# Four joints of a twelve-layer perceiver kernel: the order of reductions, products and copies between its long loops

## The chip, the core and the metric

The program runs on one core of one Trainium2 chip. The metric is the device time of one execution in microseconds (us); the figure for a kernel is the median of several runs. The engines of a core have their own instruction queues: TensorE (PE) does matrix products, with a queue of its own for loading weights in the rows (PEld), VectorE (DVE) element work and reductions, ScalarE (ACT) functions and copies, GpSimd (POOL) element work, and SyncE (SP) issues most transfers. They meet at semaphores, and at the end of each block of the program at a barrier of all engines.

## The reference, cut to what matters

128 tokens of width 256 go through four layers; each layer is an attention to 12544 context rows, a mixer, and a feed-forward part, each added to the tokens. The change touches the first layer's attention to the context and the third layer's:

```python
x = x + _L0_xattn_ref(ctx_1024, _layernorm(x), ...)
...
x = x + _L1_attn_ref(_layernorm(x), ...)
x = x + _L1_ffn_ref(_layernorm(x), ...)
x = x + _L2_xattn_ref(_layernorm(x), ctx_1024, ctx_1024, ...)

# L0: 8 heads of 64, keys rotated by position
sim = jnp.einsum('bhid,bhjd->bhij', q, k)
attn = jax.nn.softmax(sim, axis=-1)
out = jnp.einsum('bhij,bhjd->bhid', attn, v)
return out.reshape(b, m, INNER) @ Wo

# L2: 8 heads of 128, linear in the keys
f_q, f_k, f_v = proj(q), proj(k), proj(v)    # layer_norm(t, ln_g, ln_b) @ w_in.T
feat_corr = einsum('hnd,hne->hde', q_centered, q_centered) / 128
decorr_score = norm(feat_corr off the diagonal) / (D * D)
decorr_scale = exp(-5.0 * decorr_score)
feats = concatenate([q_global, k_global])    # means over the rows
h1 = maximum(layer_norm(feats @ wp_w1.T + wp_b1, ...), 0.0)
weights = softmax(h1 @ wp_w2.T + wp_b2)      # cw, vw, ww per head
mixed = cw * cosine_sim + vw * cosine_sim * decorr_scale + ww * outer(q_ratio, k_ratio)
return (mixed @ f_v) heads together @ w_out.T + b_out
```

## The kernel before, in words

Tokens lie on the 128 partitions. The context is worked in chunks of 896 rows (7 tiles of 128), 14 chunks in all. The program is a row of blocks; inside a block each engine's instructions stand in the order in which they are written, and a wait on a semaphore holds up all that is queued behind it on that engine.

**Maxima to first attention.** `rotated_keys` (from L531) projects and rotates all keys and keeps, per query and head, the running maximum of the scores: ACT copies scores to `near` (L715), DVE folds them into `running` (L656). After the last fold it reduces `running[0]` and `running[1]` to `top` (L689) and takes the maximum with `seed` (L692). Barrier. `attend` (from L931) then begins: DVE fills `zl`, `sums`, `zr` (L1026 to L1032), spreads `top` to `top_wide` (L1035), and copies PE's result to `tops` (L1038). PE clears the output bank `O` with a product of zeros (L1151), turns `top_wide` by 16 products (L1219, two records for each instruction of this type), and waits for `tops`. Then come the values of tile 0 (`values`, L1159), the scores of tile 0 (`scores`, L1176), the values of tile 1, and the loop, which begins with the scores of tile 1. Scores go alternately to two banks; the turned maxima lie in the second, the scores of tile 0 in the first. In the loop the weights are multiplied with the values by `weigh` (L1209), eight products for a tile, alternately to the lower and the upper 64 partitions of `O`.

**First layer's totals.** `sums` holds, for 8 heads, the exponentials summed over tiles but not over partitions. At the end of `l0_xattn` (from L2225) two products with a 128x128 matrix of ones (L2262) sum over partitions into two banks, DVE takes the reciprocal of both banks (L2247), multiplies the two partition halves of `O` (L2251) to `oT`, PE multiplies with the output weights `wo` (L2268), and DVE adds the result to the tokens. The weights `wo` are loaded at the start of that block.

**Third layer's bias and mean.** `FoldedKeys` (from L3267) prepares the third layer's projection inside the second layer's mixer `l1_attn`: POOL spreads the norm's offset `b` and factor `g` over 128 columns (`spread`), PE multiplies both with the weights `w` (`tensor`, L3316: 8 instructions, 16 records, into four banks), and ACT copies the two results to `bias` (L3323) and `mean` (L3324). All rows of each result are equal. In PE's queue these products stand between the mixer's last product (L3158) and the transposition of its gated output (L154 with tile `l1a_pt`); DVE's last addition (L3108) ends the mixer's tail.

**Third layer's last chain.** At the end of `l2_xattn` (from L2284) DVE squares and sums the correlations (`corr`, L2477 to L2480), copies half of the key matrix (L2486; ACT copies the other half, L2562), PE turns its blocks (L2663), and sums the correlations over partitions (L2667), ACT takes the root (L2565); then PE makes `h1` (L2672) and the weights product `G` (L2680) in parts, between which the small steps of the mixing weights lie (h1's norm and softmax on DVE, L2498 to L2515). After it PE does the shift rows (L2699), the spread mixing weights (`mix`, L2702), the first half of the weighted product (L2687), the transposition of `cb` (L2706), the second half, and the shift product (L2709). DVE copies the shift rows (L2519) and `mix` (L2521), makes `cb` and `ca`, adds eight heads to the tokens (L2533) and at last the shift product (L2535).

## Time and profile before

| what | us |
|---|---|
| median of 3 runs | 2651.54 (2651.46 to 2656.86) |
| the profiled execution's own time | 2653.88 |
| span of its profile | 2652.1 |
| PE busy | 2331.8 (88%) |
| DVE busy | 1843.2 (70%) |
| ACT busy | 1177.9 (44%) |
| POOL busy | 543.1 (20%) |

The profile is one execution. A row of the timeline gives the start in us from the span's start, the busy time, the engine, the line, the operation, what is written and read, how often it was merged, and in brackets how long the engine stood idle before it and who ended that. Instructions in 32-bit type appear on PE as two records each. The time lies a little outside the span because the span goes from the first to the last instruction.

### The profile page before, as it was taken

The page shows a single profiled execution, that of the slowest core. Times are in us where ns is not written, and L with a number is a line of the kernel's source. Part 1 is how long each engine was busy: PE and PEld are TensorE (multiplying, and loading weights), DVE is VectorE, ACT ScalarE, POOL GpSimd, SP SyncE. Part 2 cuts the span into 40 slices and gives each one's busy share as a digit, 9 for nine tenths or more (in the row PEclk, how much of TensorE's full clock was granted, in tenths as well). Part 3 has the DMA queues.
Part 4 walks back from the last instruction along what each step waited for, and adds up shares of the span by engine and source line. Part 5 has one row for each costly group of instructions (what it writes and reads, how often), then busy time and mean ns, then how long its engine had stood idle before and what let it go on. Part 6 is the DMA issues. An engine that isn't in the chain of part 4 may idle for free. (4 is left out here: it accounts for less than half of the span.)

```text
span 2652.1 us, 57497 instructions
## 1 busy us (share of the span) xinstructions
PE 2331.8 (88%) x21936; PEld 1438.8 (54%) x21938; DVE 1843.2 (70%) x2837; ACT 1177.9 (44%) x1962; POOL 543.1 (20%) x300
## 2 busy tenths in 40 slices
PE   2999979999994869999997999999997459999978
PEld 1444435666662845666665745555555325555548
DVE  6788877888886346667634288888886767777721
ACT  1455553333333326777772333333332315555552
POOL 0566640000000030000001055555662010000000
PEclk7999999999997978999997999999998659999989
DMA  7666765565554367776644422222211167667645
GB/s 250 206 221 222 227 214 145 167 190 164 172 167 172 125 161 192 167 168 150 164 98 144 158 98 97 97 97 97 95 57 43 64 134 159 149 156 164 145 122 178
DMA packets 245680, 397.63 MB, mean 150 GB/s; under 512 B 28905, under 2 KB 210288, under 8 KB 245396
## 3 DMA queue, kind: packets, MB, share of 16 engines
q1 hardware_dynamic: 239860, 393.90, 52.1%
q8 instruction: 124, 2.03, 0.3%
q10 hardware_dynamic: 5664, 1.44, 0.2%
q14 instruction: 32, 0.26, 0.0%
HBM read 316.44 MB, written 78.06 MB: 149 GB/s over the span
## 5 line engine op out<-in xcount | busy, mean ns | idle before, releaser
L1581 DVE CUSTOM_DVE_ANT_0 l3x_junk<-l3x_pm,l3x_mrow,l3x_top 128x896 bf16<-128x896 f32 x224 | 246.1, 1148 | 89.1 <-PE l3x_pm L1737 88.6
L1665 ACT ACTIVATE l1x_prob<-l1x_ring,mask_col 128x512 f32<-128x512 f32 x392 | 247.8, 684 | 117.2 <-PE l1x_ring L1757 116.2
L1668 ACT ACTIVATE l3x_prob<-l3x_ring 128x512 f32<-128x512 f32 x392 | 213.1, 595 | 161.9 <-PE l3x_ring L1761 161.9
L1115 ACT ACTIVATE l0x_att_pt<-l0x_att_pt 128x1024 f32<-128x1024 f32 x99 | 104.7, 1057 | 261.9 <-DVE l0x_att_pt L1050 261.9
L2719 POOL TENSOR_TENSOR l2x_gk<-l2x_f,first_vin 128x1024 f32<-128x1024 f32 x98 | 184.3, 1916 | 160.1 <-DVEq L2460 160.1
L1159 PE MATMUL l0x_att_pv<-l0x_wv,l0x_att_vin 128*128 128x512 f32 x392 | 194.5, 619 | 1.3 <-DVE l0x_att_tops L1038 1.3
L2592 PE MATMUL l2x_kf<-l2w_w,l2x_nin 128*128 128x512 f32 x392 | 172.1, 599 | 4.6 <-DVE l2x_f L2434 4.1
L2592 PE MATMUL l2x_kf<-l2w_w,l2w_first 128*128 128x512 f32 x392 | 170.2, 594 | 0.0
L2434 DVE SCALAR_TENSOR_TENSOR l2x_f<-l2x_kf,l2x_rs,l2w_bias 128x1024 f32<-128x1024 f32 x98 | 125.8, 1284 | 59.3 <-PE l2x_kf L2592 47.1
L1581 DVE CUSTOM_DVE_ANT_0 l1x_junk<-l1x_pm,l1x_mrow,l1x_top 128x896 bf16<-128x896 f32 x112 | 123.7, 1148 | 57.3 <-PE l1x_pm L1737 57.3
L1581 DVE CUSTOM_DVE_ANT_0 l1x_junk<-l1x_pm,first_mrow,l1x_top 128x896 bf16<-128x896 f32 x112 | 123.4, 1148 | 50.4 <-PE l1x_pm L1737 50.4
L1761 PE MATMUL l3x_ring<-l3x_ident,l3x_mtile 128*128 128x512 bf16 x392 | 151.1, 386 | 0.0
L2637 PE MATMUL l2x_M<-l2x_gk,l2x_f 128*64 128x130 f32 x1568 | 134.3, 275 | 4.4 <-PE l2x_kf L2592 4.4
L1050 DVE TENSOR_TENSOR l0x_att_pt<-l0x_att_ps,l0x_att_tops 128x1024 f32<-128x1024 f32 x99 | 121.1, 1223 | 17.7 <-PE l0x_att_ps L1176 16.5
L2592 PEld LDWEIGHTS l2x_kf<-l2w_w,l2x_nin 128*128 128x128 f32 x392 | 74.5, 192 | 97.6 <-issue 90.4
L1804 PE MATMUL l1x_O<-l1x_prob,l1x_v 128*17 128x128 f32 x3136 | 124.5, 277 | 1.1 <-ACT l1x_prob L1665 0.6
L1804 PE MATMUL l3x_O<-l3x_prob,l3x_v 128*17 128x128 f32 x3136 | 124.5, 277 | 0.2 <-ACT l3x_prob L1668 0.2
L1209 PEld LDWEIGHTS l0x_O<-l0x_att_pt,l0x_att_v 128*64 128x64 f32 x1568 | 83.6, 136 | 75.4 <-issue 72.8
L2592 PEld LDWEIGHTS l2x_kf<-l2w_w,l2w_first 128*128 128x128 f32 x392 | 74.0, 190 | 90.7 <-issue 88.3
L2438 DVE TENSOR_REDUCE first_vin<-l2x_f 128x8 f32<-128x1024 f32 x98 | 119.6, 1220 | 3.4
L1057 DVE TENSOR_TENSOR l0x_sums<-l0x_sums,l0x_att_pt 128x1024 f32<-128x1024 f32 x99 | 120.4, 1216 | 1.8 <-ACT l0x_att_pt L1115 1.1
L742 PE MATMUL l0x_max_pb<-l0x_max_xin,l0x_wk 128*128 128x448 f32 x224 | 97.7, 559 | 25.3 <-DVE l0x_max_xin L630 24.7
(730 smaller groups left out, 4934.5 us busy)
## 6 DMA issues: line engine op xcount, KB each, us to landing
first_kt<-scratch_KS SPq DMA_DIRECT2D x84, 448.0 KB, 9.3
scratch_KT<-l0x_max_kf SPq DMA_DIRECT2D x28, 896.0 KB, 5.6
l0x_att_kt<-scratch_KT SPq DMA_DIRECT2D x56, 448.0 KB, 7.1
scratch_KS<-l0x_side_kp SPq DMA_DIRECT2D x14, 1344.0 KB, 13.6
l1x_kt<-scratch_KS SPq DMA_DIRECT2D x42, 448.0 KB, 9.2
scratch_KS<-first_kt SPq DMA_DIRECT2D x14, 1344.0 KB, 5.9
l3x_kt<-scratch_KS SPq DMA_DIRECT2D x42, 448.0 KB, 9.2
l0fw_w<-L_ffn_exp_w SPq DMA_DIRECT2D x16, 1024.0 KB, 7.7
```

The lines of the kernel that those rows point to most:

```text
L1050: dve.tensor_tensor(pt[u][:, :, :], psc[u][:, :, :].rearrange("p a (b q) -> p (a b) q", q=P), tops[:, :, :], ALU.subtract).then_inc(sem(f" ...
L1057: dve.tensor_tensor(sums[:, :, :], sums[:, :, :], pt[u][:, :, :], ALU.add).then_inc(sem(f"summed{u}"), 1)
L1159: last = pe.matmul(pv[vb][:, 0:heads * vd], vin[b][:, d, s * P:(s + 1) * P], w_v[:, d, :], start=(d == 0), stop=(d == DC - 1))
L1581: dve.tensor_tensor_reduce(junk[x % 2][:, :, :], pm[x % 2][:, :, 0:SPLIT], mrow[b][:, :].rearrange("p (s k) -> p s k", s=2), 1.0, top[1 - ...
L1665: ins = act.activation(into, scores, ACT.Exp, bias=R.mask_col[:, bass.ds(m * TILES + n // 4, 1)])
L1668: ins = act.activation(into, scores, ACT.Exp)
L1761: last = pe.matmul(bank[:, :].rearrange("p (k q) -> p k q", q=P), self.mtile[b][:, t * P:(t + 1) * P], R.ident16[:, :].unsqueeze(1).broadc ...
L1804: last = pe.matmul(O[32 * k:32 * k + 17, n % 4 * P:(n % 4 + 1) * P], v[b][:, n // 4, 4 * (n % 4) + k, :], pt[n % 4][:, k, :], start=False, ...
L2434: dve.scalar_tensor_tensor(f[b][:, t, :], pf[u][:, :, :].rearrange("p a n -> p (a n)"), rs[:, at:at + 1], bias[:, :], ALU.mult, ALU.add).t ...
L2592: last = pe.matmul(pf[u][:, n, :], nin[b][:, c, t * P:(t + 1) * P], w[:, c, n * BANK:(n + 1) * BANK], start=(c == 0), stop=(c == DC - 1))
L2637: last = pe.matmul(pM[64 * g:64 * g + 64, pair // 2, upper(pair)], f[b][:, t, h * HD:h * HD + HALF], gk[b][:, t, h, :], start=False, stop= ...
L2719: pool.tensor_tensor(gk[b][:, t, :, 0:HD], f[b][:, t, :].rearrange("p (h d) -> p h d", h=H), ks[b][:, 2, t, :].unsqueeze(2).broadcast_to([ ...
```

## The change

Four stretches are reordered or merged; the computation stays the same.

- In `rotated_keys` the reduction of `running[0]` (`top_of(0)`) stands between the last fold of the first half and the last fold of the second half; the reduction of `running[1]` follows the latter. In `attend` DVE spreads `top` first and fills the three tiles after it; PE turns `top_wide` first, then does the values and scores of tile 0 and the values of tile 1, then the clearing product (`clear`), and waits for `tops` only then.
- The first layer's totals come from two products with 64 columns of ones, one into the lower and one into the upper 64 partitions of a single bank, so that one reciprocal and one multiply of 128x512 do.
- The spread matrix `bb` holds the offset in its first 64 columns and the factor in its last 64; one product of 4 instructions gives the bias in the lower 64 partitions and the mean in the upper 64, and ACT copies each half to both partition halves: four copies of 64x1024.
- In the third layer's tail the sum of the squared correlations (DVE) comes after the shift matrix, its product over partitions (PE) after the matrix is whole and into another bank, its root (ACT) after the root of h1's norm. On PE both halves of the weighted product, `mix` and the transposition of `cb` come before the shift rows; on DVE the copy of the shift rows comes after the eight additions.

The diff, cut to its changed lines (left margins shortened; `...` marks unchanged lines left out, line numbers are those before):

```diff
@@ -670,10 @@
+def top_of(p):
+    after(dve, sem(f"folded{p}"), 2 * steps + 1 + p)
+    dve.tensor_reduce(top[:, HEADS * p:HEADS * (p + 1)], running[p][:, :, :], AX.X, ALU.max).then_inc(
+        S.sem("top"), 1)
...
+    top_of(0)
...
+    top_of(1)
@@ -684,10 @@
-for p in range(2):
-    after(dve, sem(f"folded{p}"), 2 * steps + 1 + p)
-    dve.tensor_reduce(top[:, HEADS * p:HEADS * (p + 1)], running[p][:, :, :], AX.X, ALU.max).then_inc(
-        S.sem("top"), 1)
@@ -1023,6 @@
+if wide:
+    dve.tensor_copy(top_wide[:, :, :], top[:, :].unsqueeze(2).broadcast_to([P, heads, P])).then_inc(
+        S.sem("top_wide"), 1)
@@ -1032,8 @@
-dve.tensor_copy(top_wide[:, :, :], top[:, :].unsqueeze(2).broadcast_to([P, heads, P])).then_inc(
-    S.sem("top_wide"), 1)
@@ -1144,11 @@
-pe.wait_ge(S.sem("constants"), 1)
...
-pe.matmul(O[:, :], zl[:, :], zr[:, :], start=True, stop=True)
+def clear():
+    pe.wait_ge(S.sem("constants"), 1)
+    pe.matmul(O[:, :], zl[:, :], zr[:, :], start=True, stop=True)
@@ -1219,7 @@
-pe.wait_ge(S.sem("tops"), 1)
@@ -1246,6 @@
+clear()
+if wide:
+    pe.wait_ge(S.sem("tops"), 1)
@@ -2227,10 @@
-rec = sb("rec", [P, H, P])
+rec = sb("rec", [P, KC, P])
...
-pr = [mem.enter_context(nc.psum_tensor(f"l0x_pr{n}", [P, BANK], F32)) for n in range(2)]
+pr = mem.enter_context(nc.psum_tensor("l0x_pr", [P, BANK], F32))
@@ -2243,24 @@
-for n in range(2):
-    link(dve.reciprocal(rec[:, 4 * n:4 * n + 4, :], pr[n][:, :].rearrange("p (h q) -> p h q", h=4)))
-for g in range(2):
-    rows = slice(64 * g, 64 * g + 64)
-    last = dve.tensor_tensor(oT[rows, :, :], O[rows, :].rearrange("p (s q) -> p s q", s=KC),
-                             rec[rows, 4 * g:4 * g + 4, :], ALU.mult)
-    link(last)
-dve.sem_inc(S.sem("oT"), 1)
+link(dve.reciprocal(rec[:, :, :], pr[:, :].rearrange("p (s q) -> p s q", s=KC)))
+dve.tensor_tensor(oT[:, :, :], O[:, :].rearrange("p (s q) -> p s q", s=KC), rec[:, :, :],
+                  ALU.mult).then_inc(S.sem("oT"), 1)
...
-for n in range(2):
-    last = pe.matmul(pr[n][:, :], ones[:, :],
-                     sums[:, 4 * n:4 * n + 4, :].rearrange("p h q -> p (h q)"), start=True, stop=True)
+for g in range(2):
+    last = pe.matmul(pr[64 * g:64 * g + 64, :], ones[:, 0:64],
+                     sums[:, 4 * g:4 * g + 4, :].rearrange("p h q -> p (h q)"), start=True, stop=True)
@@ -2328,7 @@
-shift_rows, shift_out = pc[0:H, 0:DIM], pc[:, DIM:2 * DIM]
+shift_rows, shift_out, corr_out = pc[0:H, 0:DIM], pc[:, DIM:2 * DIM], pc[:, 0:H]
@@ -2476,8 @@
-link(dve.tensor_tensor(corr, corr, corr, ALU.mult))
-dve.tensor_reduce(cs[:, :], corr, AX.X, ALU.add).then_inc(S.sem("corr_sq"), 1)
+dve.tensor_tensor(corr, corr, corr, ALU.mult).then_inc(S.sem("corr_off"), 1)
@@ -2490,6 @@
+dve.wait_ge(S.sem("corr_off"), 1)
+dve.tensor_reduce(cs[:, :], corr, AX.X, ALU.add).then_inc(S.sem("corr_sq"), 1)
@@ -2515,8 @@
-dve.wait_ge(S.sem("shift_rows"), 1)
-link(dve.tensor_copy(rows[:, :], shift_rows))
@@ -2531,6 @@
+dve.wait_ge(S.sem("shift_rows"), 1)
+dve.tensor_copy(rows[:, :], shift_rows).then_inc(S.sem("rows"), 1)
@@ -2561,10 @@
+norm_scalar(act, S, "h", nw3, rows=H)
...
-act.activation(dec[:, :], pt[:, 0:H], ACT.Sqrt).then_inc(S.sem("corr_root"), 1)
+act.activation(dec[:, :], corr_out, ACT.Sqrt).then_inc(S.sem("corr_root"), 1)
...
-norm_scalar(act, S, "h", nw3, rows=H)
@@ -2663,9 @@
-pe.wait_ge(S.sem("corr_sq"), 1)
-pe.matmul(pt[:, 0:H], ones[:, :], cs[:, :], start=True, stop=True).then_inc(S.sem("corr_total"), 1)
-pe.wait_ge(S.sem("corr_root"), 1)
@@ -2673,6 @@
+pe.wait_ge(S.sem("corr_sq"), 1)
+pe.matmul(corr_out, ones[:, :], cs[:, :], start=True, stop=True).then_inc(S.sem("corr_total"), 1)
@@ -2694,18 @@
+weighted(0)
+pe.wait_ge(S.sem("dw"), 1)
+pe.matmul(mix_out, ones[0:H, :], dw[:, :, :].rearrange("p h k -> p (h k)"),
+          start=True, stop=True).then_inc(S.sem("mix"), 1)
+weighted(1)
+pe.wait_ge(S.sem("cb"), 1)
+pe.transpose(cb_rows, cb[:, :], R.ident[:, :]).then_inc(S.sem("cb_turned"), 1)
...
+pe.wait_ge(S.sem("corr_root"), 1)
...
-pe.wait_ge(S.sem("dw"), 1)
-pe.matmul(mix_out, ones[0:H, :], dw[:, :, :].rearrange("p h k -> p (h k)"),
-          start=True, stop=True).then_inc(S.sem("mix"), 1)
-weighted(0)
-pe.wait_ge(S.sem("cb"), 1)
-pe.transpose(cb_rows, cb[:, :], R.ident[:, :]).then_inc(S.sem("cb_turned"), 1)
-weighted(1)
...
+pe.wait_ge(S.sem("rows"), 1)
@@ -3121,7 @@
-R.folded.scalar(act, pa)
+R.folded.scalar(act, pa[:, 0:2, :])
@@ -3158,7 @@
-R.folded.tensor(pe, pa)
+R.folded.tensor(pe, pa[:, 0:2, :])
@@ -3271,7 @@
-self.mean, self.gb = room[:, 0:self.W], room[:, self.W:self.W + DIM].rearrange("p (c t) -> p c t", c=DC)
+self.mean = room[:, 0:self.W]
@@ -3291,8 @@
-pool.tensor_copy(self.bb[:, :, :], self.b[:, :].unsqueeze(2).broadcast_to([P, DC, P])).then_inc(S.sem("bb"), 1)
-pool.tensor_scalar(self.gb, self.g[:, :].unsqueeze(2).broadcast_to([P, DC, P]), 1.0 / DIM, None,
+n = P // 2
+pool.tensor_copy(self.bb[:, :, 0:n], self.b[:, :].unsqueeze(2).broadcast_to([P, DC, n])).then_inc(S.sem("bb"), 1)
+pool.tensor_scalar(self.bb[:, :, n:P], self.g[:, :].unsqueeze(2).broadcast_to([P, DC, n]), 1.0 / DIM, None,
@@ -3310,18 @@
-for k, spread in enumerate((self.bb, self.gb)):
-    for n in range(2):
-        for c in range(DC):
-            last = pe.matmul(banks[:, 2 * k + n, :], spread[:, c, :], self.w[:, c, n * BANK:(n + 1) * BANK],
-                             start=(c == 0), stop=(c == DC - 1))
+for n in range(2):
+    for c in range(DC):
+        last = pe.matmul(banks[:, n, :], self.bb[:, c, :], self.w[:, c, n * BANK:(n + 1) * BANK],
+                         start=(c == 0), stop=(c == DC - 1))
...
-act.activation(self.bias[:, :], banks[:, 0:2, :].rearrange("p a n -> p (a n)"), ACT.Copy)
-act.activation(self.mean, banks[:, 2:4, :].rearrange("p a n -> p (a n)"), ACT.Copy).then_inc(S.sem("bias"), 1)
+halves = slice(0, P // 2), slice(P // 2, P)
+for to, have in ((self.bias, halves[0]), (self.mean, halves[1])):
+    for rows in halves:
+        last = act.activation(to[rows, :], banks[have, :, :].rearrange("p a n -> p (a n)"), ACT.Copy)
+last.then_inc(S.sem("bias"), 1)
```

## Rows read from the trace of the kernel before

**Rows 1.** DVE timeline, first joint (start, busy us, engine, line, operation)
```profile
392.12 1.09 DVE L656 TENSOR_TENSOR l0x_max_running<-l0x_max_running,l0x_max_near 128x1792 bf16<-128x1792 bf16 x1 [1.76 <-ACT l0x_max_near L715]
393.13 3.94 DVE L689 TENSOR_REDUCE l0x_top<-l0x_max_running 128x4 f32<-128x1792 bf16 x2
...
397.86 0.17 DVE L1026 MEMSET l0x_att_zl<- 128x128 f32 x1 [0.59 <-PEq L568]
...
399.67 0.69 DVE L1035 COPY l0x_att_top_wide<-l0x_top 128x1024 f32<-128x1024 f32 x1
```

**Rows 2.** Timeline of PE at the first joint
```profile
399.69 2.07 PE L1151 MATMUL l0x_O<-l0x_att_zr,l0x_att_zl 128*128 128x512 f32 x2 [9.38 <-DVE l0x_att_zr L1032]
401.56 3.10 PE L1219 MATMUL l0x_att_ps<-ident,l0x_att_top_wide 128*128 128x128 f32 x16
405.98 1.98 PE L1159 MATMUL l0x_att_pv<-l0x_wv,l0x_att_vin 128*128 128x512 f32 x4 [1.32 <-DVE l0x_att_tops L1038]
...
410.90 1.16 PE L1176 MATMUL l0x_att_ps<-l0x_q,l0x_att_kt 64*128 64x128 f32 x16
```

**Rows 3.** Waits in the first attention's loop, 412 to 815 (total, times, longest)
```profile
PE l0x_att_ps L1176 <- PE l0x_O L1209: 5.1, 14, 0.7
```

**Rows 4.** Timeline of the loop's end and the second joint
```profile
808.15 1.09 PE L1209 MATMUL l0x_O<-l0x_att_pt,l0x_att_v 128*64 128x128 f32 x16 [2.29 <-ACT l0x_att_pt L1115]
...
816.18 3.78 PE L2262 MATMUL l0x_pr<-l0x_sums,l0x_ones 128*128 128x512 f32 x4 [1.77 <-DVE l0x_ones L2244]
...
820.00 6.75 DVE L2247 RECIPROCAL l0x_rec<-l0x_pr 128x512 f32<-128x512 f32 x2 [3.87 <-PE l0x_pr L2262]
826.79 1.41 DVE L2251 TENSOR_TENSOR l0x_oT<-l0x_O,l0x_rec 64x512 f32<-64x512 f32 x2
```

**Rows 5.** DMA issues around the second joint (size each, median us to landing)
```profile
l0x_wo<-L_xattn_Wo SPq DMA_DIRECT2D x1, 512.0 KB, 3.9
```

**Rows 6.** Timeline of the third joint, all engines
```profile
1427.34 5.68 PE L3316 MATMUL l1a_pa<-l2w_w,l2w_bb 128*128 128x512 f32 x8
...
1432.23 0.42 DVE L3105 TENSOR_TENSOR l1a_xn<-l1a_xn,l1a_g 128x256 f32<-128x256 f32 x1
...
1436.49 1.02 ACT L3323 ACTIVATE l2w_bias<-l1a_pa 128x1024 f32<-128x1024 f32 x1 [5.96 <-PE l1a_pa L3316]
...
1438.43 0.42 DVE L3108 TENSOR_TENSOR tokens<-tokens,l1a_po 128x256 f32<-128x256 f32 x1 [1.29 <-PE l1a_po L3165]
```

**Rows 7.** Stretches: length, busy PE, PEld, DVE, ACT, POOL; PEclk, DMA share, GB/s
```profile
402.00:404.00 2.00, 2.00 (x11) 2.00 (x11) 0.00 (x0) 0.00 (x0) 0.00 (x0) 0.51 1.02 213
...
1430.00:1432.00 2.00, 2.00 (x5) 0.87 (x4) 1.58 (x6) 0.21 (x1) 0.00 (x0) 0.66 0.02 7
2021.00:2023.00 2.00, 2.00 (x8) 1.22 (x7) 0.44 (x3) 1.24 (x3) 0.00 (x0) 0.78 0.00 0
```

**Rows 8.** Timeline of DVE at the fourth joint
```profile
2012.23 1.22 DVE L2480 TENSOR_REDUCE l2x_cs<-first_vin 128x8 f32<-128x1024 f32 x1
...
2022.31 0.17 DVE L2505 COPY l2x_h1T<-l2x_pt 128x8 f32<-128x8 f32 x1 [1.00 <-PE l2x_pt L2692]
...
2034.88 0.42 DVE L2535 TENSOR_TENSOR tokens<-tokens,l2x_C 128x256 f32<-128x256 f32 x1
```

**Rows 9.** Timeline of PE at the fourth joint
```profile
2017.48 1.02 PE L2672 MATMUL l2x_pt<-l2x_wp,l2x_gT 128*8 128x128 f32 x4 [0.27 <-ACT l2x_dec L2565]
2018.43 3.68 PE L2680 MATMUL l2x_kf<-l2x_f,l2x_Msb 128*128 128x256 f32 x8
...
2024.45 3.62 PE L2699 MATMUL l2x_C<-l2x_f,l2x_shift 128*8 128x256 f32 x16
...
2028.33 2.00 PE L2687 MATMUL l2x_M<-l2x_f 128*128 128x256 f32 x8
...
2032.09 0.69 PE L2709 MATMUL l2x_C<-l2x_rows,l2x_cbT 8*128 8x256 f32 x2
```

**Rows 10.** Timeline of ACT at the fourth joint
```profile
2011.77 2.05 ACT L2562 ACTIVATE l2x_Msb<-l2x_M 64x130 f32<-64x130 f32 x8 [3.86 <-PE l2x_M L2642]
```

## The prediction

> **What bounds the kernel now.** I read the trace joint by joint, because the change touches only four short stretches between long loops: the ordered instructions of each stretch show who waits for whom, the waits of the loop behind it show whether a head start survives, and the granted clock of the stretch shows at which speed TensorE (PE) runs there. The share of busy time over the whole span says nothing about these stretches.
>
> At the first joint (maxima to first attention) one engine works while the others stand: VectorE (DVE) waits 1.76 us for the last copy of scores, folds, then reduces both halves in 3.94 us [rows 1]. After the barrier it fills three tiles before it spreads the maxima, and PE opens with the clearing product, spreads the maxima (3.10 us) and then stands 1.32 us for their copy [rows 2]. The loop behind it is PE's: its scores waited 5.1 us in all, and for PE's own weighing [rows 3]. So time won before the loop is kept to its end. At the second joint the path is PE 3.78, DVE 6.75 for two reciprocals, DVE 1.41 for two half multiplies [rows 4]. At the third, DVE has its gated rows ready at 1432.65, but the transposition stands in PE's queue behind 16 records of the folding products, the first eight of which took 5.68 us [rows 6]. At the fourth, PE's small product for h1 waits for ScalarE's (ACT's) root [rows 9], and DVE waits for PE and not PE for DVE in the h1 chain (1.00 us idle) [rows 8].
>
> **First joint.** The first half's reduction, 1.97 us by [rows 1] (3.94 for two), goes into DVE's wait of 1.76 us. It has a wait for its own fold ahead of it (0.1 us, my estimate from the few hundredths between neighbouring rows there). So the second fold, which is queued behind it, starts 0.2 to 0.3 late, and of 1.97 some 1.65 are won. Nobody else ends later: ACT's last copy is what the fold waits for, and the storing queue's last issues lie before that.
>
> In the attention block PE now starts behind the spreading copy alone: 397.86 + 0.69 = 398.6 instead of 399.69 [rows 1, 2], 1.1 us earlier; the three memsets lie beside PE's spreading. PE then runs spreading, values, scores, values, clearing without a gap: the copy of the maxima (DVE) lies beside values and scores, which use another bank. If that cover were gone, the 1.32 us would come back. The clock decides the rest. It rose at 403.96 (a mean of 0.51 in 402 to 404), 4.3 us after PE began [rows 7]. Clearing took 2.07 us for two records at the lower level (1.2 GHz); at the higher one four such records take 1.98 [rows 2], so clearing moved behind costs about 1.0. In exchange the first values product moves partly into the slow part. With the clock 4.3 us after PE's start again, I add from PE's start: spreading 3.25, values 2.35 (0.95 us of it slow), scores 1.1, values 1.9, clearing 0.95: 9.55 instead of 11.2 (399.69 to 410.90), so 1.65 + 1.1 = 2.75 won. With the clock 6.2 us after PE began, as it came at the fourth joint (below), 1.9. I take 2.3, between the two. **First joint: 1.65 + 2.3 = 3.95**, bounds 3.2 to 4.5.
>
> **Second joint.** One reciprocal of 128x512 instead of two: 3.37 won. One multiply over 128 rows instead of two over 64: a row's time goes by its 512 columns (64x512 took 0.70, and 128x256 took 0.42 at the end of the fourth joint [rows 4, 8]), so 0.70 won. The totals become two products of 64 columns that write different partition halves. In the loop such products overlap: 16 records of 128 columns, in pairs on alternate halves, took 1.09 us [rows 4], where four full-width records of 512 columns take 1.98 [rows 2], thus 16 of 128 also 1.98. Here each product is two records, in program order; only the second record of the first can run beside the first of the second: three steps in place of four, 0.9 of 3.78. Bounds: 0 with no overlap, 1.9 with full overlap. The Trainium skill, "TensorEngine Tiling (Array Packing)", section Theoretical Speedup, gives up to two times for a stationary side of 64 or less. By it the totals would fall to half and the end to 2639.0 instead of 2640.0; I stay with the order of the records. The next PE step needs the output weights: issued with the block, landed after a median 3.9 us [rows 5], by about 820; the product will start near 823. That load doesn't become late. PE is idle some 4 us instead of 8, so that product may keep the higher clock (up to 1.8 us more); I count nothing. **Second joint: 3.37 + 0.70 + 0.9 = 5.0**, bounds 4.1 to 7.7.
>
> **Third joint.** Half the folding records go. The first eight end at 1427.34 + 5.68 = 1433.0, the transposition follows at once (gated rows ready at 1432.65), and DVE's last addition, which came 2.4 us after the folding (1436.45 to 1438.85 [rows 6]), would end at 1435.4: 3.4 earlier. But ACT's two copies of 128x1024 (1.02 us [rows 6]) become four of 64x1024. No such row exists; the nearest are 128x1024 and 64x130 at 0.26 [rows 10], eight in 2.05. 0.26 for an eighth of the columns is far over an eighth of 1.02, so there is a fixed part, and nothing in either says that half the rows cost less. I take 1.02 each: ACT ends at 1433.06 + 4.08 = 1437.1, after DVE, and the block with it. 1438.85 − 1437.1 = 1.7. **ACT is what is late next.** If half the rows cost half, 3.4. The clock rose at 1431.4 (mean 0.66 in 1430 to 1432), 4.1 us after folding began [rows 7]; 6.2 us after it, eight records at the lower level (3.78 for four [rows 4]) would take up to 7 and the gain would be 0.3. **Third joint: 1.5**, bounds 0.3 to 3.4. GpSimd's smaller fills lay off the path.
>
> **Fourth joint.** DVE's reduction of 1.22 us [rows 8] leaves the place ahead of the matrix copies, for the stretch in which DVE waits for PE's turning (0.6 of it sticks out). PE's turning comes 1.1 earlier, the product for the norm no longer stands ahead of h1, nor does ACT's root: h1 comes 1.9 earlier. The first half of the weights product (3.68 us at the lower clock [rows 9]) needs DVE's copy behind the reduction and the norm product (0.6) behind that, so it starts only 0.9 earlier; DVE's h1 chain, 1.6 earlier, stays covered by it. ACT's wait for the total now stands behind the h1 root; queued behind it are the exponential and the copies of the weights product, which it clears before they are needed. Then PE's order: the shift rows (3.62 us [rows 9]) leave the place ahead of the mix, the second half of the weighted product (2.0, the row of the first half) moves ahead of cb's transposition, so DVE's eight additions start some 1.5 earlier. But the rows' copy (0.4), the last product (0.69) and two hand-overs now stand behind the additions, where the product lay under them: 1.2 back. Net of the reorder 0.3, with the head start of 0.85: 1.1. DVE's new waits for shift rows hold up the last addition alone; PE ends shift rows near the sixth addition, so they are covered by under 1 us; beyond that each us costs one. The clock rose at 2021.9 (mean 0.78 in 2021 to 2023), 6.2 us after PE's first step of the chain and 4.4 after h1 [rows 7, 9]; at the early end the first half of weights is shortened to 2.2 won, at the late end nothing is. The next stage issues all its loads at its own start, so they move along. **Fourth joint: 1.1**, bounds 0 to 2.2.
>
> **Sum.** 3.95 + 5.0 + 1.5 + 1.1 = 11.55. The profiled execution took 2653.88 with a span of 2652.10; it lies 2.3 above the median of the three runs, 2651.54, and would become 2642.3 with a span of 2640.6. For the median: 2651.54 − 11.5 = 2640.0.
>
> **Rivals.** (B) *The clock comes late at three joints* as at the fourth now: 3.2 + 4.5 + 0.3 + 0 = 8.0, so 2643.5. For it: rises came anywhere from 4.1 to 6.2 us after PE began [rows 7]. Against: all at once. (C) *Half-height copies cost half, or the clock comes early*: third joint 3.4 and second 6.5 with first 4.0 and fourth 1.5 gives 15.4: 2636.1. For it: a short PE pause at joint two. Against: nothing shows ACT cheaper by rows. (D) *The runs fall on the upper level* of the three of before (2656.86, 5.4 above the median) together with late clocks: 2643.5 + 5.4 = 2648.9; the upper level alone gives 2645.4. (E) *Slower*: PE's opening of the attention is never granted the higher clock. Each us at the lower level costs half a us of PE's loop; from 23 us on it eats all 11.5, and with 26 us the time is 2653. Against it: PE got its clock in a run with a gap of 1.32 us [rows 2, 7], and the new run has none. *It doesn't do what it says* can be only at the totals (no overlap): 0.9 lost, 2640.9, within the forecast.
>
> **How the numbers follow.** Forecast 0.60, B 0.15, C 0.12, D 0.10, E 0.03. Range 2634.5 to 2645.5: the sums of bounds are 7.6 (2643.9) and 17.8, which asks for every upper end at once; 17 gives 2634.5, and the upper level alone gives 2645.4. Within 0.2% (5.3 us, about what a measurement of this kernel tells from no change) lies D; faster are the forecast, B and C: 0.87.
>
> **What would show it.** One reduction before the last fold, and the reductions' end 1.65 us sooner relative to ACT's last copy; from the attention's first DVE instruction to the second scores 10.3 to 11.2 us instead of 13.0; one reciprocal, and totals in some 2.9 us; four ACT copies of 1.02 us as the last work of the third joint; the last addition of the fourth joint waiting for PE. It would be wrong if the loop behind joint one began to wait for DMA, if the half-height copies were shorter, or if the shift rows ended after the additions.

## The result and the profile after

The changed kernel takes 2643.59 us in the median of 8 runs (2642.38 to 2645.01), the kernel before 2651.62 beside it (8 runs): 8.03 us less, a ratio of 0.9967 with a 95% interval of 0.9956 to 0.9977. The forecast was 11.55 less. The profiled execution after took 2645.01 with a span of 2643.2, against 2653.88 and 2652.10.

The four joints, each from one fixed point to another in both traces (differences of start times; in joint 1 from the end of the last copy). The first norm of a stage is VectorE's first instruction of the layer norm there (`BATCH_NORM_STATS2` on the tokens); a scaled key tile is one `l2x_f` that VectorE makes from the product `l2x_kf`:

| stretch | before | after | won | forecast |
|---|---|---|---|---|
| 1: end of the last copy of scores to second scores product | 18.81 | 15.29 | 3.52 | 3.95 |
| 2: memset of ones to the last addition | 16.17 | 10.18 | 5.99 | 5.0 |
| 3: first norm of its stage to that of the next | 36.43 | 34.81 | 1.62 | 1.5 |
| 4: `corr` times `off` to the next stage's first norm | 26.50 | 24.49 | 2.01 | 1.1 |
| third layer's attention: first norm to the 29th scaled key tile | 139.64 | 144.29 | −4.65 | 0 |

The joints won 13.1 us, more than forecast. The last row gives 4.65 back, in a stretch that the diff doesn't touch. The rest of the span comes to another 0.4 won, from pieces of both signs: 1.7 won in the fourth layer's attention and 1.1 in the stage behind joint 3, 0.95 lost in the last stage, and smaller ones. In all the span is 8.9 shorter in these two executions.

One trace is one execution, and the granted clock meets a joint otherwise in each. In the traces taken for the experiments below, where a joint's code is as before or as changed and nothing is added at it, joint 1 takes 18.4 to 19.0 before (6 traces) and 13.9 to 15.3 after (5), joint 3 36.3 to 36.5 (6) and 34.6 to 34.8 (6), joint 4 25.4 to 26.5 (6, in the mean 26.1) and 24.5 to 25.9 (8, in the mean 25.0). The means differ by 4.4 in joint 1 and by 1.1 in joint 4, so the 3.52 of the one is small for it and the 2.01 of the other large.

**Joint 1.** VectorE's timeline of the kernel after (start, busy us, engine, line, operation):

```profile
389.35 1.09 DVE L656 TENSOR_TENSOR l0x_max_running<-l0x_max_running,l0x_max_near 128x1792 bf16<-128x1792 bf16 x1 [3.69 <-ACT l0x_max_near L718]
390.47 2.02 DVE L675 TENSOR_REDUCE l0x_top<-l0x_max_running 128x4 f32<-128x1792 bf16 x1
392.41 1.08 DVE L656 TENSOR_TENSOR l0x_max_running<-l0x_max_running,l0x_max_near 128x1792 bf16<-128x1792 bf16 x1
393.53 2.02 DVE L675 TENSOR_REDUCE l0x_top<-l0x_max_running 128x4 f32<-128x1792 bf16 x1
...
396.29 0.69 DVE L1030 COPY l0x_att_top_wide<-l0x_top 128x1024 f32<-128x1024 f32 x1 [0.54 <-PEq L568]
```

One of the two reductions of [rows 1] now lies ahead of the last fold (392.41). TensorE's timeline of the same kernel:

```profile
397.03 3.79 PE L1224 MATMUL l0x_att_ps<-ident,l0x_att_top_wide 128*128 128x128 f32 x16 [6.63 <-DVE l0x_att_top_wide L1030]
400.61 3.06 PE L1164 MATMUL l0x_att_pv<-l0x_wv,l0x_att_vin 128*128 128x512 f32 x4
403.60 1.16 PE L1181 MATMUL l0x_att_ps<-l0x_q,l0x_att_kt 64*128 64x128 f32 x16
404.69 1.98 PE L1164 MATMUL l0x_att_pv<-l0x_wv,l0x_att_vin 128*128 128x512 f32 x4
406.51 1.02 PE L1156 MATMUL l0x_O<-l0x_att_zr,l0x_att_zl 128*128 128x512 f32 x2
```

The wait of 1.32 us of [rows 2] is gone and the clearing product costs 1.02 instead of 2.07. The spreading takes 3.79, not 3.10: the clock rose at 402.96, 5.9 us after TensorE began (a mean of 0.76 in the stretch of [rows 7]):

```profile
402.00:404.00 2.00, 2.00 (x9) 0.74 (x9) 0.62 (x3) 0.00 (x0) 0.00 (x0) 0.76 1.06 219
```

**Joint 2.** Timeline of the kernel after, for [rows 4]:

```profile
813.04 1.97 PE L2263 MATMUL l0x_pr<-l0x_sums,l0x_ones 128*64 128x512 f32 x4 [0.61 <-DVE l0x_ones L2251]
815.06 3.36 DVE L2253 RECIPROCAL l0x_rec<-l0x_pr 128x512 f32<-128x512 f32 x1 [2.08 <-PE l0x_pr L2263]
818.45 0.69 DVE L2254 TENSOR_TENSOR l0x_oT<-l0x_O,l0x_rec 128x512 f32<-128x512 f32 x1
...
822.99 0.42 DVE L2257 TENSOR_TENSOR tokens<-tokens,l0x_py 128x256 f32<-128x256 f32 x1 [3.85 <-PE l0x_py L2269]
```

The totals take 1.97 us where they took 3.78; the reciprocal and the multiply are halved.

**Joint 3.** Timeline of the kernel after, for [rows 6]:

```profile
1419.19 5.84 PE L3319 MATMUL l1a_pa<-l2w_w,l2w_bb 128*128 128x512 f32 x8
...
1424.07 0.42 DVE L3108 TENSOR_TENSOR l1a_xn<-l1a_xn,l1a_g 128x256 f32<-128x256 f32 x1
...
1425.07 2.04 ACT L3329 ACTIVATE l2w_bias<-l1a_pa 64x1024 f32<-64x1024 f32 x2 [2.69 <-PE l1a_pa L3319]
...
1427.00 0.42 DVE L3111 TENSOR_TENSOR tokens<-tokens,l1a_po 128x256 f32<-128x256 f32 x1 [1.29 <-PE l1a_po L3168]
1427.12 2.05 ACT L3329 ACTIVATE first_vin<-l1a_pa 64x1024 f32<-64x1024 f32 x2
```

ScalarE's four copies end last, at 1429.17, 1.75 us behind VectorE's addition.

**Joint 4.** VectorE's timeline of the kernel after, for [rows 8]:

```profile
2008.74 1.21 DVE L2494 TENSOR_REDUCE l2x_cs<-first_vin 128x8 f32<-128x1024 f32 x1
...
2025.51 0.41 DVE L2535 COPY l2x_rows<-l2x_C 8x256 f32<-8x256 f32 x1
2026.78 0.42 DVE L2537 TENSOR_TENSOR tokens<-tokens,l2x_C 128x256 f32<-128x256 f32 x1 [0.85 <-PE l2x_C L2712]
```

and TensorE's, for [rows 9]:

```profile
2011.19 3.38 PE L2681 MATMUL l2x_kf<-l2x_f,l2x_Msb 128*128 128x256 f32 x8
...
2020.99 3.62 PE L2708 MATMUL l2x_C<-l2x_f,l2x_shift 128*8 128x256 f32 x16
2026.07 0.67 PE L2712 MATMUL l2x_C<-l2x_rows,l2x_cbT 8*128 8x256 f32 x2 [1.46 <-DVE l2x_rows L2535]
```

The shift rows end at 2024.6, before the additions do (2025.5), so they are covered; the last addition waits for TensorE.

**Where time is given back.** Stretches of the kernel before from the first norm of the third layer's attention on (length, busy PE, PEld, DVE, ACT, POOL; granted clock, DMA share, GB/s):

```profile
1514.90:1516.90 2.00, 1.64 (x4) 0.87 (x5) 1.59 (x8) 0.67 (x2) 0.00 (x0) 1.00 0.29 77
1516.90:1518.90 2.00, 2.00 (x6) 0.90 (x5) 1.47 (x7) 0.20 (x1) 0.00 (x0) 1.00 0.33 60
...
1554.90:1558.90 4.00, 4.00 (x8) 1.74 (x7) 3.30 (x4) 2.07 (x3) 4.00 (x3) 0.65 0.00 0
```

and the same stretches of the kernel after:

```profile
1504.20:1506.20 2.00, 1.69 (x3) 0.78 (x4) 1.59 (x8) 0.62 (x2) 0.00 (x0) 0.82 0.29 77
1506.20:1508.20 2.00, 2.00 (x4) 0.90 (x3) 1.46 (x8) 0.20 (x1) 0.00 (x0) 0.50 0.47 76
...
1544.20:1548.20 4.00, 4.00 (x5) 1.78 (x6) 3.97 (x4) 3.45 (x4) 4.00 (x3) 0.50 0.00 0
```

TensorE waits 3.31 us at the head of that stage in both kernels. Before, it then works at the upper level; after, the clock falls 1.27 us behind the first norm. Some 39 us behind the norm it falls in both kernels, and stays down longer after (0.50 over the whole third stretch, against 0.65). TensorE's timelines there, before:

```profile
1515.26 1.96 PE L2650 MATMUL l2x_M<-first_mrow 128*128 128x512 f32 x4 [3.31 <-DVE l2x_gk L2414]
1517.05 3.60 PE L2592 MATMUL l2x_kf<-l2w_w,l2w_first 128*128 128x512 f32 x8
```

and after:

```profile
1504.51 2.80 PE L2652 MATMUL l2x_M<-first_mrow 128*128 128x512 f32 x4 [3.31 <-DVE l2x_gk L2415]
1507.11 4.49 PE L2594 MATMUL l2x_kf<-l2w_w,l2w_first 128*128 128x512 f32 x8
```

The same twelve records take 1.7 us longer (2.80 + 4.49 against 1.96 + 3.60); 2.95 more are lost up to the 29th tile.

### The profile page after: what moved, and what is told of

It is laid out like the page before. It is cut to its first block and busy times, and to the rows that moved or that the text cites. A ratio compares the mean times of both kernels' runs of the same rounds, so it can differ in the third digit from the quotient of the medians.

```text
span 2643.2 us, 57482 instructions
## 1 busy us (share of the span) xinstructions
PE 2330.3 (88%) x21928; PEld 1438.6 (54%) x21930; DVE 1838.9 (70%) x2835; ACT 1179.8 (45%) x1964; POOL 542.7 (21%) x300
## 5 line engine op out<-in xcount | busy, mean ns | idle before, releaser
L1054 DVE TENSOR_TENSOR l0x_att_pt<-l0x_att_ps,l0x_att_tops 128x1024 f32<-128x1024 f32 x99 | 121.0, 1222 | 19.4 <-PE l0x_att_ps L1181 18.4
L745 PE MATMUL l0x_max_pb<-l0x_max_xin,l0x_wk 128*128 128x448 f32 x224 | 97.6, 559 | 26.1 <-DVE l0x_max_xin L630 25.6
```

The source lines that it names most:

```text
L1054: dve.tensor_tensor(pt[u][:, :, :], psc[u][:, :, :].rearrange("p a (b q) -> p (a b) q", q=P), tops[:, :, :], ALU.subtract).then_inc(sem(f" ...
```

## The experiments

With each kernel the kernel before was timed again beside it, and I compare differences from that time, not times. Theory A: the joints' gains simply add up to the end. Theory B: later stretches give part of them back, by the clock.

**Each joint alone** (four kernels, each with the hunks of one joint on the kernel before; before: 2652.76, 33 runs).

```diff
+                    top_of(0)
                     fold(1, 2 * number(b, i) + 2, number(b, i) + 2)
+                    top_of(1)
...
+                    dve.tensor_copy(top_wide[:, :, :], ...
...
+                clear()
```


> The first joint alone (maxima to first attention). In the changed kernel's profile this stretch gave 3.4 to 3.5 us, and the four stretches together some 13 us by their rows, while the median moved by 8.0. Theory A (each stretch keeps what its rows show, the rest of the loss belongs to the one profiled execution): 2651.6 - 3.5 = 2648.1. Theory B (a shifted or shortened stretch makes stretches behind it slower, in every execution): the stretch itself shows 3.4 again, the time moves by 1.5 to 2.5 only. The clock decides the opening: 6 us from PE's start to the higher level gave 1.9 of it, 4.3 us would give 2.7.


```diff
+                        last = pe.matmul(pr[64 * g:64 * g + 64, :], ones[:, 0:64],
...
+                    link(dve.reciprocal(rec[:, :, :], pr[:, :].rearrange("p (s q) -> p s q", s=KC)))
```


> The second joint alone (totals in one reciprocal). Its stretch from the first totals product to the last addition took 15.95 us before and 9.95 in the changed kernel. Theory A: 6.0 less in this kernel, 2645.6. Theory B: the stretch shows 6.0, the time 3.5 to 5. My prediction's order of records (three steps) would show totals of 2.9 us here; full overlap 2.0.


```diff
+                last = pe.matmul(banks[:, n, :], self.bb[:, c, :], self.w[:, c, n * BANK:(n + 1) * BANK],
...
+            for rows in halves:
+                last = act.activation(to[rows, :], banks[have, :, :].rearrange("p a n -> p (a n)"), ACT.Copy)
```


> The third joint alone (bias and mean in one product). Theory A: 1.6 less, 2650.0, with four copies of ACT of 1.02 us as the last work of the mixer. Theory B: 1.6 in the stretch, and anything from 0 to 3 in the time, as the third layer's loop behind it begins at another moment of the clock.


```diff
+                    dve.tensor_reduce(cs[:, :], corr, AX.X, ALU.add).then_inc(S.sem("corr_sq"), 1)
...
+                    weighted(1)
...
+                    pe.wait_ge(S.sem("rows"), 1)
```


> The fourth joint alone (third layer's last chain). Its stretch from the squaring of the correlations to the last addition took 23.9 us before and 21.9 in the changed kernel. Theory A: 2.0 less, 2649.6; predicted were 1.1. Theory B: under 1 less, as the third layer's loop ahead of it, whose instructions lie in the same block, starts otherwise.

| alone | median (11 runs each) | change | ratio, interval | its joint in its profile | norm to 29th tile |
|---|---|---|---|---|---|
| joint 1 | 2650.92 | −1.84 | 0.9994 (0.9985 to 1.0003) | −4.92 | 139.66 |
| joint 2 | 2648.91 | −3.85 | 0.9987 (0.9978 to 0.9996) | −5.97 | 144.03 |
| joint 3 | 2652.57 | −0.19 | 0.9998 (0.9989 to 1.0007) | −1.77 | 144.09 |
| joint 4 | 2651.61 | −1.15 | 0.9995 (0.9986 to 1.0004) | −1.31 | 139.66 |

The changes sum to −7.0, near the whole change and far from the joints' own 14: B. Two of the kernels show the longer opening of the third layer, two don't. Joint 3 alone brings nothing measurable: it wins 1.8 and its opening costs 4.45. By its trace the stage behind the joint won another 1.27, and the last chain of the third layer, whose code it leaves alone, took 1.1 less, so the two don't simply add up to a loss. (In joint 1's profile the clock rose 2.8 us after TensorE began at its opening, where it took 5.9 in the changed kernel, so its 4.92 is the upper end.) Only joint 2's interval leaves out no change at all, so single sizes are not settled here.

**Is it the clock?** Needless products at the head of the third layer's attention, into a bank cleared right behind them, in the changed kernel and in the kernel before (the kernel before beside them: 2652.88, 21 runs).

```diff
+                    for n in range(9):
+                        pe.matmul(pM[:, 0, 0:P], R.ident[:, :], R.ident[:, :], start=True, stop=True)
                     folded.wait_all(pe)
```


> The changed kernel with nine needless products (identity by identity, overwritten by the products that clear the bank) put at the head of TensorE's work in the third layer's attention, where it idles 3.31 us until VectorE's constants are there. Theory B (the third layer's opening gives back up to 4.4 us because the granted clock falls after that pause): no stretch at 0.5 within 10 us of that point, the time from the stage's first norm to its 29th scaled key tile is 139.6 and not 144.3, and the median falls by 1.5 to 4 us. Rival C (the loss there is instruction fetch or transfers, or a matter of each execution): the stretch stays at 143 to 144 in the profile, the median within 0.7 us of the changed kernel.

> The kernel before with the same nine products at the same place. Theory B (the earlier arrival brought the fall of the clock there, which the profile of before does not have): no gain, within 0.7 us of before. Rival C2 (whether the clock falls there is drawn anew in each execution, in the kernel before too): the same gain as in the changed kernel, 1 to 3 us.

In the changed kernel: 2639.84 (5 runs), ratio 0.9951 (0.9937 to 0.9964), 13.0 below before, 5.0 more than the change alone and over the 1.5 to 4 that I expected. In the kernel before: 2653.76 (11 runs), ratio 1.0002 (0.9993 to 1.0011), 0.9 slower than without, which is no measurable change. TensorE's timeline of the changed kernel with them:

```profile
1501.26 2.25 PE L2650 MATMUL l2x_M<-ident 128*128 128x128 f32 x18 [2.19 <-PEq L79]
1503.34 1.88 PE L2654 MATMUL l2x_M<-first_mrow 128*128 128x512 f32 x4
1505.06 3.60 PE L2594 MATMUL l2x_kf<-l2w_w,l2w_first 128*128 128x512 f32 x8
```

Eighteen records, as a product is two, hold the first tile up by 0.88 in both kernels. In the changed one the clock stays up, and norm to 29th tile takes 140.30: 3.99 less than without. In the kernel before, the same products only cost (140.53 against 139.64). So the loss is the clock's, and the changed kernel has it where the kernel before hasn't.

**What brings the fall?** Products behind TensorE's last one of the stage before, which put off the next stage's beginning (before: 2651.98, 21 runs):

```diff
                 X.output(pe, E - 1, hT[(E - 1) % 2], py[:, 0:DIM], whole=False)
+                for n in range(8):
+                    pe.matmul(ph[0][:, 0, 0:P], R.ident[:, :], R.ident[:, :], start=True, stop=True)
```


> The kernel before with eight needless products (0.117 us each at the upper level, 0.94 us) behind TensorE's last product of the second layer's last stage, where VectorE's last addition covers 0.45 us of them: the third layer's attention begins about 0.5 us later, and nothing else is changed. Theory D (the fall of the clock there goes by the moment of arrival alone: the first norm comes 56.26 us after the clock's last fall upstream in the kernel before, which stays up, and 56.3 to 56.9 us after it in every traced kernel that fell): the clock falls about 1.2 us after the first norm, norm to 29th scaled tile takes 144 instead of 139.6, and the kernel takes 4 to 5.5 us more than before. Rival E (the changed code brings the fall, by its instructions or transfers): 0.5 us more.

> The changed kernel with 24 of the same products at the same place: 2.81 us, 0.45 of them covered, so the third layer's attention begins about 2.4 us later. Theory D (moment of arrival): that much later the opening meets the clock as the kernel before does, the clock does not fall, norm to 29th tile takes 139.6 instead of 144.3, and the kernel is 1 to 2.5 us faster than the changed one although TensorE does more. Rival E (the changed code): 2.4 us slower than the changed kernel, 2646.

Kernel before with eight: 2655.88 (11 runs), 3.9 slower, ratio 1.0014 (1.0004 to 1.0023). I had counted a product as one record; it is two, so the stage began 1.32 later, not 0.5. The rest is the fall, which now comes in this kernel too. Its stretches:

```profile
1516.10:1518.10 2.00, 1.68 (x2) 0.71 (x3) 1.59 (x8) 0.63 (x2) 0.00 (x0) 0.61 0.28 76
1518.10:1520.10 2.00, 2.00 (x4) 0.92 (x3) 1.46 (x8) 0.20 (x1) 0.00 (x0) 0.53 0.56 57
```

and TensorE's timeline, with a pause that is even shorter than the 3.31 us of the kernel before:

```profile
1511.62 1.95 PE L3426 MATMUL l1f_ph<-ident 128*128 128x128 f32 x16
1516.42 3.63 PE L2650 MATMUL l2x_M<-first_mrow 128*128 128x512 f32 x4 [2.85 <-DVE l2x_gk L2414]
```

Norm to 29th tile takes 142.04: 1.32 + 2.40 = 3.7 of the 3.9. None of the change's hunks is in this kernel, so they are not needed for the fall (against E).

Changed kernel with 24: 2646.70 (11 runs), 5.3 below before where the changed kernel is 8.0 below. The stage began 4.76 later, not 2.4, for the same reason, so it missed the moment at which it was aimed, and the clock fell 0.26 ahead of the norm. That fall was cheaper (141.87, 2.4 less than 144.29). E's time (2646) was met by 4.8 of delay less 2.4, not by its mechanism; D's sign was missed. That a delay alone can gain is not shown.

All profiles together, worked out from the trace's record of the granted clock: how long behind the clock's last fall upstream the third layer's first norm comes, and what happened.

| kernel | norm behind last fall upstream | clock at the opening | norm to 29th tile |
|---|---|---|---|
| before; joint 1; joint 4 | 56.26; 56.24; 56.27 | stays up | 139.64 to 139.66 |
| joint 2 alone | 56.32 | falls | 144.03 |
| split copies; after; joint 3 | 56.56; 56.75; 56.81 | falls | 144.55; 144.29; 144.09 |
| products at joint 1, two kinds | 56.83; 56.84 | falls | 143.06; 142.44 |
| before + 8 late | 57.58 | falls | 142.04 |
| after + 24 late | 61.69 | falls | 141.87 |
| filled head: before; together; after | 56.27; 56.54; 56.85 | stays up | 140.30 to 140.53 |

The two ends of one such distance, in the stretch of the kernel before in which the clock fell last (0.84 over 1 us is a fall at 1458.69, and the norm is at 1514.95):

```profile
1458.00:1459.00 1.00, 0.00 (x0) 0.00 (x0) 0.58 (x1) 1.00 (x5) 0.00 (x0) 0.84 0.00 0
```

Two readings. In these executions the kernel before stood beside the brink: 56.27 stays up, 56.32 falls. And with joint 1's gain, far upstream, that distance differs by 0.03 and with joint 2's by 0.06, no more than between two executions of the same code up to there (56.75 in the changed kernel, 56.85 with its head filled); what moves it by more are edits close ahead of it (joint 3 by 0.5, the delays). The Trainium skill, "TensorE: Matmul & The Clock Gate", section What's actually happening, says that the gate's measuring does not start anew with a kernel, so the moment of a change goes by where the work lands; the table agrees for the fall. Joint 2's kernel lies so close to the brink that its executions may differ: its profiled one was its slowest (2652.16 against a median of 2648.91). I take that for the reason of its small gain; the others have no trace, so it is not shown.

**Joint 3's last work.** One of ScalarE's four copies moved to VectorE, into its wait of 1.29 us.

```diff
+        dve.wait_ge(S.sem("bias"), 1)
+        dve.tensor_copy(self.mean[rows, :], banks[rows, :, :].rearrange("p a n -> p (a n)")).then_inc(S.sem("bias"), 1)
```


> The changed kernel with one of joint 3's four ScalarE copies (1.02 us each, one behind the other, the last ending 1.75 us after VectorE's last addition) given to VectorE, into its 1.3 us wait for the product ahead of that addition. Theory A (ScalarE's fourth copy is what is late at the end of that stage): the stage ends 0.7 to 1.0 us earlier and the kernel takes 2642.6 to 2642.9. Rival (the stage's end is set elsewhere, or the addition is held up by the copy as long as ScalarE is relieved): within 0.3 us of the changed kernel.

Measured: 2644.62 (5 runs), ratio 0.9966 (0.9952 to 0.9979), 8.3 below before: no difference from the changed kernel, where A expected up to 1.0. Its timeline:

```profile
1422.48 1.02 ACT L3328 ACTIVATE first_vin<-l1a_pa 64x1024 f32<-64x1024 f32 x1 [2.52 <-PE l1a_pa L3320]
...
1423.53 2.04 ACT L3331 ACTIVATE l2w_bias<-l1a_pa 64x1024 f32<-64x1024 f32 x2
1423.60 1.23 DVE L3337 COPY first_vin<-l1a_pa 64x1024 f32<-64x1024 f32 x1 [0.48 <-ACT first_vin L3328]
1424.86 0.42 DVE L3112 TENSOR_TENSOR tokens<-tokens,l1a_po 128x256 f32<-128x256 f32 x1
```

The joint is 1.11 shorter (33.70), so ScalarE was what was late there; the next stage takes 0.65 more (75.12 against 74.47), and the opening still falls. In the next stage 0.4 of the 0.65 lies in TensorE's first 64 records of 128x128, which take 9.49 instead of 9.08 us: the clock rose there 8.3 us behind the stage's first norm instead of 7.5.

**Joint 1's opening.** Products while TensorE waits for the maxima: first at the head of the attention's block, then behind the last product of the stage of the maxima.

```diff
+                    for n in range(24):
+                        pe.matmul(O[:, 0:P], R.ident[:, :], R.ident[:, :], start=True, stop=True)
                     pe.wait_ge(S.sem("top_wide"), 1)
```


> The changed kernel with 24 needless products (identity by identity, into the bank that is cleared later) at the head of TensorE's work in the first attention, in the 6.6 us in which it waits for the widened maxima. Theory B (the opening goes at half clock because TensorE has been idle, and the granted clock rose 6 us after its work began): the clock is at 1.0 by about 399 instead of 403, the products of the opening take 2.0 instead of 3.8 us and the median falls by 2 to 4 us. Rival (the clock does not follow these products, or they end later than the maxima): no gain, or up to 2 us slower.

Measured: 2647.44 (11 runs), ratio 0.9978 (0.9969 to 0.9987), 5.4 below before, so 2.6 slower than the changed kernel, and last copy to second scores takes 19.35. TensorE's timeline:

```profile
396.50 7.56 PE L1223 MATMUL l0x_O<-ident 128*128 128x128 f32 x48 [6.27 <-PEq L568]
403.89 1.95 PE L1226 MATMUL l0x_att_ps<-ident,l0x_att_top_wide 128*128 128x128 f32 x16
```

The block begins for TensorE only when VectorE has ended the stage, so all 48 records stand in the way; the spreading does drop from 3.79 to 1.95.

```diff
                 run_ahead(pe, steps, prepare, both, score_all)
+                after(pe, sem("k1_read"), 2 * DC * steps)
+                for n in range(23):
+                    pe.matmul(p1[:, 0:P], R.ident[:, :], R.ident[:, :], start=True, stop=True)
```


> The changed kernel with 23 needless products behind TensorE's last product of the stage of the maxima (they end the stage and not the attention, whose block begins only when every engine has ended the stage), from 390.4 to about 395.8, beside VectorE's reductions. Theory B (the opening goes at the lower level because TensorE has been idle): the clock is up by about 400 instead of 403, the 16 products of the opening or those behind them run at the upper level, and the kernel takes 1 to 3 us less than the changed one. Rival (the products hold up the end of the stage, or the rise comes no earlier): no gain, or 0.5 us slower.

Measured: 2642.50 (5 runs), ratio 0.9963 (0.9949 to 0.9976), 9.5 below before: 1.4 more than the changed kernel, the size that was expected (1 to 3), but inside both intervals. TensorE's timeline:

```profile
389.30 6.92 PE L799 MATMUL l0x_max_p<-ident 128*128 128x128 f32 x46
397.27 2.05 PE L1227 MATMUL l0x_att_ps<-ident,l0x_att_top_wide 128*128 128x128 f32 x16 [1.04 <-DVE l0x_att_top_wide L1033]
```

The opening runs at the upper level, but the 46 records end the stage 0.95 later: 1.49 us now lie between VectorE's last maxima and its first work in the attention, where 0.54 did. Last copy to second scores takes 13.70 instead of 15.29. That is not yet a gain of the products: three other traces of the changed opening have 14.10 to 14.38 without them (the split copies, the filled head, the 24 late), as here with the filled head:

```profile
397.40 3.64 PE L1224 MATMUL l0x_att_ps<-ident,l0x_att_top_wide 128*128 128x128 f32 x16 [7.01 <-DVE l0x_att_top_wide L1030]
400.87 1.88 PE L1164 MATMUL l0x_att_pv<-l0x_wv,l0x_att_vin 128*128 128x512 f32 x4
```

And from the last copy to the memset of ones behind the first attention it is 420.2 with the products, and 419.5 to 420.7 in the four traces without them. So that warming the opening gains something is not shown.

**Together**, in smaller sizes (before: 2652.72, 9 runs):

```diff
+                for n in range(17):
+                    pe.matmul(p1[:, 0:P], R.ident[:, :], R.ident[:, :], start=True, stop=True)
...
+                    for n in range(5):
+                        pe.matmul(pM[:, 0, 0:P], R.ident[:, :], R.ident[:, :], start=True, stop=True)
...
+                R.folded.vector(dve, pa[:, 0:2, :])
```


> The changed kernel with three of the edits in smaller sizes: five needless products at the head of the third layer's attention (two instructions of 0.12 us each at the upper level, 1.2 us in all, inside the wait of 1.1 us, where nine had delayed the stage by 0.88), 17 behind the stage of the maxima (23 had held its end up by about 1.3 us) and VectorE's share of joint 3's copies. If the needless products act by the clock alone, this is the run with nine (2639.8) less 0.9, less 1 to 2.5 for joint 1's opening, less 0.5 for the copies: 2636 to 2638.5, and norm to 29th scaled tile is 139.4 to 139.9. Rival (five products are too few and the clock falls at the third layer's opening): 2639.5 to 2642, with 142 to 144.3 there.

Measured: 2638.39 (5 runs, 2637.82 to 2639.51), ratio 0.9946 (0.9933 to 0.9960): 14.3 below before; its slowest run is 2.9 us under the fastest of the changed kernel. What each of the three edits adds to the 13.0 of the filled head can't be told apart. Five products keep the clock up without holding the stage up (first norm to first tile 7.21, as before); norm to 29th tile is 140.31, 0.4 over what I expected. Joint 1 takes 12.62, joint 3 33.78.

## Why the prediction was right in its sign and 3.5 us too good

The time lay in the range and above the forecast. That it came so near is partly luck: the joints won 1.6 more than forecast, and a loss of 4.65 behind them was not foreseen, and the two errors have opposite signs. Rival B's number (2643.5) was met and its mechanism was not: it took 8.0 from clocks that come late at the joints, and the joints won 13.1.

- **Joint 1, maxima**: 1.65 forecast, 1.65 measured (last copy to the attention's first VectorE work 4.12 instead of 5.77).
- **Joint 1, opening**: 2.3 forecast between 1.9 and 2.75; 1.87 measured in this profile, as the clock rose 5.9 us after TensorE began: the late end. The range was too narrow: in the four other traces with this opening (joint 1 alone, split copies, filled head, 24 late) the clock rose 2.8 to 3.7 us after TensorE began and the opening won 3.0 to 3.4. That the time won is kept through the first attention's loop held here (398.50 before, 398.51 after, to the last scores) and in joint 1 alone; in the other three the loop took 0.8 to 0.9 more, as the clock had fallen before its last weighing of a full tile (1.97 us instead of 1.09).
- **Joint 2**: "three steps in place of four, 0.9 of 3.78" failed. The saving is 1.81, full overlap, and that at the lower level. The four records start two by two (813.04 twice, then 813.94 and 813.95), which I read as one of each column half, not in the order I had put them in. The Trainium skill's "TensorEngine Tiling (Array Packing)", section Theoretical Speedup, gives up to two times for 64 columns; I had set that aside, and the trace agrees with it (3.78 against 1.97). Reciprocal (3.39) and multiply (0.72) came as forecast.
- **Joint 3**: 1.5 forecast, 1.62 measured; "ACT is what is late next" held, with copies of 1.02 us for 64 rows as for 128, nothing lost or won between them.
- **Joint 4**: 1.1 forecast, 2.01 measured in these two profiles. Counted from `corr` times `off`, the first half of the weights product began 1.15 earlier (0.9 forecast), took 0.3 less (0 forecast) as the clock rose 2.9 us after its start instead of 3.5, and what remains, 0.56, I put down to the reorder (0.3 forecast). Over all traces the means differ by 1.1, as forecast, so the 0.9 over it may belong to these two executions.
- **Sum**: the step that failed is that the joints' gains are simply added up. I weighed the clock inside the joints and followed only joint 1's gain into the stage behind it; for the stages behind the other joints the sum has no term. With joint 3 the third layer's attention begins earlier in the run but 0.5 us later behind the clock's last fall (56.75 against 56.26), the clock falls at its opening, and 4.65 of 13.1 are lost again. With that pause filled the kernel lies 13.0 below the kernel before (9.5 to 16.7 by the interval), near the joints' 13.1.

Open: why joint 1 alone brought 1.84 in the median where its rows show 4.9 and the third layer's opening stays up (its interval reaches 4.0), and why joint 2 alone brought 3.85 where its rows show 6.0 (its interval reaches 5.8).

## What to carry to other kernels

A gain ahead of a short pause of TensorE moves the moment at which the pause meets the clock, and that can cost more than the gain: read the granted clock of every pause behind the edit, not only of the stretch that is edited. Where a pause can't be removed, some needless products in it, sized from their record count and ending before the wait does, held the clock up here; what of them sticks out of the wait delays the next stage (0.88 of 2.25 us with the filled head, 1.32 of 1.95 and 4.76 of 5.52 with the late products). Products that write separate column halves can be worth having for the overlap alone (3.78 to 1.97 us here). And a stretch in which the clock changes needs several traces: joint 4's unchanged code took 25.4 to 26.5 us, a spread as large as the 1.1 that was forecast.

## What the runs showed of the hardware that was not expected

- A pause of TensorE of 3.31 us left the clock up or not by a few hundredths of arrival (56.27 against 56.32 us behind the last fall upstream, one trace each), and one of 2.85 us brought it down.
- At one and the same opening, joint 1's in the changed order, the clock rose 2.8 to 5.9 us after TensorE began (five traces).
- Joint 1's gain, 4.9 us in its profile, left the third layer's arrival behind the clock's last fall as it was to 0.03 us. The head start was not used up: in that profile the norm comes 5.63 us earlier than before (1509.32 against 1514.95), and the fall upstream comes 5.6 earlier too (1453.08 against 1458.69). Why the fall moves along is open.
- A 32-bit product of 128x128 is two records of 0.12 us each at the upper level; 48 took 7.56 us in a stretch that began at the lower one.
